# Order of the first loads, the layer norm and the folded-weight products at the start of a two-layer block

**Profiler page.** The page is one execution under the profiler, slowest core; times in us unless marked ns, Lnnn a source line. Parts: engine busy times, 40 slices in busy tenths (PEclk is TensorE's granted clock), DMA queues, the critical chain, the costliest instruction groups (busy, mean ns, idle before and its releaser), DMA issues.

```text
span 148.0 us, 3132 instructions; the slowest of 8 cores (146.9 to 148.0 us)
## 1 busy us (share of the span) xinstructions
PE 135.3 (91%) x1091; PEld 118.2 (80%) x1091; DVE 99.5 (67%) x346; ACT 84.7 (57%) x180; POOL 47.4 (32%) x80
## 2 busy tenths in 40 slices
PE   6978999999999999999975997999999998989971
PEld 4757998988999999999944996878787877678631
DVE  0567988895655678765557889768795959592121
ACT  3045877465418453347957455858676874738640
POOL 8441360691679702000676144020510213000000
PEclk9999999999999999999999569999999999999999
DMA  3999970000000000077039112012003000000001
GB/s 124 234 261 315 324 292 9 0 2 0 4 0 2 0 4 0 0 213 213 7 96 319 53 35 52 4 41 48 4 2 86 4 0 0 0 4 0 0 20 55
DMA packets 3395, 10.47 MB, mean 71 GB/s; under 512 B 650, under 2 KB 1276, under 8 KB 2996
## 3 DMA queue, kind: packets, MB, share of 16 engines
q1 hardware_dynamic: 3072, 10.17, 23.2%
q10 hardware_dynamic: 308, 0.10, 0.3%
HBM read 5.75 MB, written 0.26 MB: 41 GB/s over the span
## 4 chain that ended last, share of the span: by engine, by line
PE 62%; DVE 17%; ACT 5%; DMA 5%; POOL 4%; issue 4%; SPq 1%; DVEq 0%; ACTq 0%; POOLq 0%
PE banks L1027 60%; DMA experts<-experts_dram 5%; DVE junk L970 4%; DVE actT L886 2%; DVE kz L948 2%; POOL ln L604 1%; DVE zs L825 1%; ACT experts L450 1%; PE banks L1229 1%; ACT W1s L405 1%; POOL W1s L608 1%; DVE gt L813 1%; ACT hp L432 1%; DVE carry L827 1%; POOL zl L630 1%
## 5 line engine op out<-in xcount | busy, mean ns | idle before, releaser
L970 DVE CUSTOM_DVE_ANT_0 junk<-banks,mask 128x384 f32<-128x384 f32 x64 | 31.6, 553 | 3.0 <-PE banks L1027 2.6
L528 ACT ACTIVATE sil<-banks,pack 128x384 f32<-128x384 f32 (+1 forms) x32 | 16.9, 527 | 20.5 <-PE banks L1027 20.5
L1027 PE MATMUL banks<-xh,W1s 128*128 128x384 f32 (+1 forms) x128 | 25.4, 320 | 1.3 <-POOL W1s L608 1.1
L450 ACT ACTIVATE experts<-banks 128x512 f32<-128x512 f32 x32 | 18.2, 598 | 9.1 <-PE banks L1027 9.0
L886 DVE SCALAR_TENSOR_TENSOR actT<-banks,pack,sil 128x384 f32<-128x384 f32 (+1 forms) x32 | 17.2, 548 | 7.0 <-ACT sil L528 6.7
L1027 PEld LDWEIGHTS banks<-xh,W1s 128*128 128x128 f32 x128 | 19.5, 190 | 1.9 <-ACT xh L413 1.5
L1027 PE MATMUL banks<-experts,actT 128*128 128x128 f32 x160 | 20.4, 276 | 0.0
L1027 PEld LDWEIGHTS banks<-experts,actT 128*128 128x128 f32 x160 | 19.4, 191 | 0.2 <-issue 0.2
L871 DVE SCALAR_TENSOR_TENSOR x_tok<-banks,w,x_tok 128x128 f32<-128x128 f32 x40 | 11.8, 345 | 4.5 <-PE banks L1027 3.8
L1027 PE MATMUL banks<-xl,W1s 128*128 128x384 f32 (+1 forms) x64 | 14.6, 309 | 0.0
L608 POOL TENSOR_TENSOR W1s<-experts,W1s 128x512 fp32r<-128x512 f32 x7 | 9.1, 1307 | 16.0 <-ACT W1s L405 16.0
(11 more groups left out here) (212 smaller groups left out, 249.6 us busy)
## 6 DMA issues: line engine op xcount, KB each, us to landing
experts<-experts_dram SPq DMA_DIRECT2D x8, 384.0 KB, 11.9
W1s<-kz SPq DMA_DIRECT2D x1, 1536.0 KB, 7.0
W1s<-W1s SPq DMA_DIRECT2D x1, 1536.0 KB, 7.0
pack<-pack_dram SPq DMA_DIRECT2D x1, 1028.0 KB, 15.0
W1s<-ks SPq DMA_DIRECT2D x8, 78.0 KB
pack<-pack_dram SPq DMA_DIRECT2D x1, 578.5 KB, 10.3
x_tok<-x_dram SPq DMA_DIRECT2D x1, 320.0 KB, 5.0
rcount<-rcount_dram SPq DMA_DIRECT2D x1, 320.0 KB, 12.4
```

The costliest lines, as they stand in the source:

```text
L450: S.activation(pT[:, n % 8, :], bank[score_bank(n)[0]], ACT.Exp, bias=e_["otherm"] if PARTS[i // 2] == "other" else 0.0).then_inc(p_ready, 1)
L528: S.activation(sil[:, u % 2, 0:n], bank[2 * (u % 2)][:, 0:n], ACT.Silu, bias=b1[:, j, e:e + 1]).then_inc(sil_ready, 1)
L970: V.tensor_tensor_reduce(junk[:, 2 * (n % 2) + m, :].rearrange("p (k n) -> p k n", k=3), scores[:, :, m * P:(m + 1) * P], mask1[:, tile, : ...
L1027: return pe.matmul(o, l, r_, start=first, stop=last, **k)
```

**Starting point.**

| what | value |
|---|---|
| median of three runs | 150.68 us (150.5 to 151.4) |
| the profiled execution | 149.88 us; its span on the slowest core, 148.0 us |
| TensorE busy | 135.3 us (91%) |
| VectorE busy | 99.5 us (67%) |
| ScalarE busy | 84.7 us (57%) |
| GpSimd busy | 47.4 us (32%) |
| granted TensorE clock, mean of a core | 0.969 to 0.977 |

**Reference program.**

```python
xn = _layernorm(x, axis=-1)
x = x + _L0_attn_ref(xn, ...) + _L0_ffn_ref(xn, ...)
xn = _layernorm(x, axis=-1)
x = x + _L1_attn_ref(xn, ...) + _L1_ffn_ref(xn, ...)

def _L0_attn_ref(...):
    Q = x @ WQ.T
    K = x @ WK.T
    invQ = Q @ Winv.T
    invK = K @ Winv.T
    fwd_r = Q @ V_b * jnp.cumsum(K @ W_b, axis=1)
    inv_r = jnp.cumsum(invK @ V_b, axis=1) * (invQ @ W_b)
    ...
    return out @ WO.T

def _L0_ffn_ref(...):
    logits = xf @ Wr + br
    topk_val, topk_idx = jax.lax.top_k(logits, K)
    h = jnp.einsum('nd,edh->enh', xf, W1) + b1[:, None, :]
    a, g = jnp.split(h, 2, axis=-1)
    act = jax.nn.silu(a) * g
    out_e = jnp.einsum('enh,ehd->end', act, W2) + b2[:, None, :]
    ...
```

**Modification.** W1 of expert 0 gets a transfer and a semaphore of its own, issued between the two token transfers; the rest of expert 0 (its W2) follows where the whole expert stood. VectorE normalises the first three tiles right behind their own moments and takes the moments of the other five after that. GpSimd makes the low part of expert 0 only when the first tiles are normalised. The inverse products move from behind the first expert's hidden products to between the two groups of router logits of the second expert, into another bank of PSUM; ScalarE copies them out one activation later. The zero products ahead of the first transposes go from 23 to 14, those behind them from 2 to 3.

```diff
--- before.py
+++ after.py
@@ -33,7 +33,7 @@
 NX = NO + ST
 CHUNKS = ((0, 3), (3, 5))
 R_AT = (4, 2)
-WARM = (23, 2)
+WARM = (14, 3)
 LN2_AT = 5
 QK_AT = E - 1
 X2B = (6, 3)
@@ -266,6 +266,7 @@
 
 
         xo_in, xh_ready, xn2h_ready = sem("xo_in"), sem("xh_ready"), sem("xn2h_ready")
+        first_in = sem("first_in")
         x_in, early_in, pack0_in, pack1_in = sem("x_in"), sem("early_in"), sem("pack0_in"), sem("pack1_in")
         small_in, rcount_in, b1_in = sem("small_in"), sem("rcount_in"), sem("b1_in")
         expert_in = [sem(f"expert_in{e}") for e in range(E)]
@@ -347,9 +348,11 @@
         @block.sync
         def _(sp):
             sp.dma_start(x[:, LN1[0], :], a["x"][:, LN1[0], :]).then_inc(x_in, 16)
+            sp.dma_start(experts[:, 0, 0:2 * HF], a["experts"][0][:, 0:2 * HF]).then_inc(first_in, 16)
             sp.dma_start(x[:, LN1[1], :], a["x"][:, LN1[1], :]).then_inc(xo_in, 16)
             for e in range(E):
-                sp.dma_start(experts[:, e, :], a["experts"][e]).then_inc(expert_in[e], 16)
+                part = slice(0 if e else 2 * HF, 2 * HF + 2 * D)
+                sp.dma_start(experts[:, e, part], a["experts"][e][:, part]).then_inc(expert_in[e], 16)
                 if e == 1:
                     sp.dma_start(pack0[:, 0:B1], a["pack0"][:, 0:B1]).then_inc(pack0_in, 16)
                 if e == 3:
@@ -401,7 +404,7 @@
                 S.activation(xn2T[:, cols[c]], bank[X2B[c]][:, 0:width[c]], ACT.Copy).then_inc(xn2T_ready, 1)
 
             def high(e):
-                act.wait_ge(expert_in[e], 16)
+                act.wait_ge(expert_in[e] if e else first_in, 16)
                 S.activation(W1h[e], experts[:, e, 0:2 * HF], ACT.Copy).then_inc(w1h_ready, 1)
 
             def xT_out(c):
@@ -475,9 +478,9 @@
                 act.wait_ge(pack0_in, 16)
                 S.activation(bb[:, 0:1], w["bias_b"], ACT.Identity, scale=w["al_bi"], bias=w["bias_b"]).then_inc(bb_ready, 1)
                 act.wait_ge(set1_ps, 1)
-                S.activation(w["vb"][:, R:2 * R], bank[4][:, 0:R], ACT.Copy)
-                S.activation(w["wb"][:, R:2 * R], bank[4][:, R:2 * R], ACT.Copy)
-                S.activation(woT[:, :], bank[4][:, 2 * R:2 * R + D], ACT.Copy).then_inc(set1_sb, 1)
+                S.activation(w["vb"][:, R:2 * R], bank[6][:, 0:R], ACT.Copy)
+                S.activation(w["wb"][:, R:2 * R], bank[6][:, R:2 * R], ACT.Copy)
+                S.activation(woT[:, :], bank[6][:, 2 * R:2 * R + D], ACT.Copy).then_inc(set1_sb, 1)
                 act.wait_ge(bb_ready, 1)
                 S.activation(bb[:, 1:2], w["bias_t"], ACT.Identity, scale=w["al_tri"], bias=bb[:, 0:1]).then_inc(bb_ready, 1)
 
@@ -531,7 +534,7 @@
                             xh_out(1)
                             xT_out(1)
                             high(2)
-                        if u == 2:
+                        if u == 3:
                             weights_out()
                     if c == 0 and e == 1:
                         others()
@@ -609,6 +612,7 @@
                                  ALU.subtract).then_inc(w1l_ready, 1)
 
             root(LN1[0], 1)
+            pool.wait_ge(xn_ready, 1)
             low(0)
             root(LN1[1], 2)
             low(2)
@@ -780,10 +784,9 @@
             dve.wait_ge(x_in, 16)
             link(statistics(*CHUNKS[0]))
             variance(LN1[0])
+            normalise1(0)
             dve.wait_ge(xo_in, 16)
-            statistics(CHUNKS[0][1], NX - 1)
-            normalise1(0)
-            link(statistics(NX - 1, NX))
+            link(statistics(CHUNKS[0][1], NX))
             variance(LN1[1])
             x_low(0)
             normalise1(1)
@@ -1049,9 +1052,9 @@
             def inverses():
 
                 pe.wait_ge(pack0_in, 16)
-                mm(bank[4][:, 0:R], w["Winv"], w["wb"][:, 0:R])
-                mm(bank[4][:, R:2 * R], w["Winv"], w["vb"][:, 0:R])
-                pe.transpose(bank[4][:, 2 * R:2 * R + D], w["WO"], ident).then_inc(set1_ps, 1)
+                mm(bank[6][:, 0:R], w["Winv"], w["wb"][:, 0:R])
+                mm(bank[6][:, R:2 * R], w["Winv"], w["vb"][:, 0:R])
+                pe.transpose(bank[6][:, 2 * R:2 * R + D], w["WO"], ident).then_inc(set1_ps, 1)
 
             def logits(c):
                 pe.wait_ge(xT_ready, c + 1)
@@ -1263,9 +1266,9 @@
                     hidden(c, e)
                     if c == 0 and e == 0:
                         transposes1(1)
-                        inverses()
                     if c == 0 and e == 1:
                         logits(0)
+                        inverses()
                         logits(1)
                     if e == R_AT[c]:
 
@@ -1305,7 +1308,7 @@
                         pe.wait_ge(shift_sb, 1)
                         wk.run(layer1, EARLY_STEPS)
                     if c == 0 and e == 1:
-                        pe.wait_ge(set1_sb, 1)
+                        pe.wait_ge(expert_in[0], 16)
                     if c == 0 and e == 2:
                         folded()
                         pe.wait_ge(lg_used, 1)
```

**Effect.** The edit cost 0.67% of the run time.

The changed kernel takes 151.87 us (median of 20 runs, 150.76 to 152.72) against 150.68 us for the kernel before (median of 20, 150.1 to 152.09). The ratio is 1.0067, with a 95% interval of 1.0048 to 1.0087. It is slower by 1.0 us by the ratio (1.2 us by the medians), where a gain of 0.2 us was forecast. The profiled execution took 151.1 us.

The account below looks back on a forecast made before the run. TensorE was taken to set the pace from the second expert's start at 14.60 us, itself set by a VectorE chain. -0.9 us there and +0.7 us for the inverse products gave -0.2 us: 150.4 us, range 149.6 to 151.1 us.

Parts of the forecast that it names:

- a gain of 0.2 us: Whole kernel: 0.9 us sooner start of the second expert against 0.7 us for the inverse products; no change that matters.
- The start at 14.60 us should become about 13.7 us.: TensorE's first hidden product of the second expert, released by a VectorE chain, was to start at about 13.7 us.
- the other tokens as the last thing to come, near 8 us: Start of the kernel: the other tokens, landing at 6.19 us before, were to land near 8 us after the change.
- 0.9 us was counted: Other tokens' root on GpSimd: to start near 9.7 us instead of 10.60 us, 0.9 us sooner.
- landing of W1, near 5.8 us: Start of the kernel: W1 of expert 0 was to land near 5.8 us; expert 0 landed at 8.67 us before.
- cost about 0.7 us: Five inverse products of some 0.14 us each, moved from TensorE's wait into its gapless stretch, were to cost about 0.7 us.
- the way to lose over 1%: Fewer warm-up products and idle time leave TensorE at its lower clock into the second expert: 152.2 us; chance 0.07.
- The predicted 1.8 us: Second expert on TensorE at the lower clock: 3.5 us of work at half speed was to add 1.8 us.
- The sum itself: Whole kernel: -0.9 + 0.7 = -0.2 us, so 150.4 us.

**Why the prediction was wrong.**

"Landing" below is the time at which VectorE takes up the first three token tiles; "start of the second expert" is TensorE's first hidden product of that expert; "folded products" are those of the weights alone behind it; a core's span runs from its first to its last instruction.

**The main cause.** With W1 of expert 0 at second place in the load queue, ahead of the other tokens, the first token tiles land later, and on some cores much later, and the new order of the work hands that lateness on without slack. With only these two transfers swapped back the kernel took 150.08 us, ratio 0.9996 (0.9964 to 1.0028), where the changed kernel has 1.0067 (1.0048 to 1.0087) and, repeated, 1.0070; the slowest core's span was 148.21 us, against 149.02 to 149.20 us in the kernels with W1 second that were measured with it or later. In profiled executions the first tiles landed at 4.76 us in the mean and 6.08 us at the latest with W1 second (32 cores), and at 4.39 and 5.60 us with the other tokens second (24 cores). When all later transfers of the queue waited for them, they landed at 3.40 to 3.95 us. The transfers behind them are thus the reason for most of the scatter. Of the loss of 1.0 us in the repeated measurement, 0.7 us lie in the slowest core's span; 0.3 us lie outside the spans (time of a run less its longest span) and go with the number of zero products.

**The step that failed: "The start at 14.60 us should become about 13.7 us."** The prediction worked this out from the rows of one core, on which the first tiles had landed at 3.61 us, the earliest of the eight cores, and counted on the other tokens as the last thing to come, near 8 us. On the slowest core of the changed kernel the first tiles landed at 5.97 us. There the other tokens were not the bound: VectorE took up their moments at 9.66 us, with no wait. From the landing on, moments, root, normalising, the other tokens' moments, their root and their normalising stand in one row on VectorE and GpSimd, followed by the low part of expert 1 and the gate product, 9.5 us long, and the second expert started at 15.47 us. In the mean of the cores it started at 14.35 us, against 14.32 us before: no gain, where 0.9 us was counted.

For an early landing the gain exists and is larger than forecast. Tiles landed at 3.61 us on one core of each kernel: the second expert started there at 14.60 us before and at 13.12 us after, 1.48 us sooner, and the folded products behind it began at 21.30 and 20.35 us. But such a core does not set the time. The prediction's landing of W1, near 5.8 us, was within the range (ScalarE took it up at 5.30 to 7.26 us over the cores), and the start of the second expert did not wait for it.

**Why the kernel before did not suffer from it.** There GpSimd took the second root behind the low part of W1, that waited for W1's landing, and ScalarE took up W1 between 7.49 and 8.73 us on all cores. Also, where the first tiles came late, four of the five moments of the other tokens ran while GpSimd took the first root. A landing at 5.01 us gave a start at 14.04 us; after the change a landing at 5.11 us gave 14.72 us. What looked like a wait to be removed was the slack that covered a scattering transfer.

**The inverse products: "cost about 0.7 us".** These products of the weights were moved out of a wait of TensorE into its stretch without waits. The mechanism was right in the trace and the size a little off: the stretch from the second expert's start to the folded products grew from 6.70 to 7.23 us on every core, 0.53 us. With them put back alone the mean of the cores fell by 0.37 us. The slowest core (149.19 +- 0.22 against 149.20 +- 0.10 us) and the ratio, 1.0068 (1.0032 to 1.0104), show no gain, but are too wide to rule out one of 0.4 us; what they cost in the time is not settled.

**The clock.** The prediction named it as the way to lose over 1%. The granted clock did fall: on core 1 of the changed kernel TensorE stood idle for 2.56 us ahead of the first transposes and was then granted 0.83 in the mean from 5 to 15 us, that is partly the lower of its two levels, 1.2 GHz, where the kernel before had 1.00 on all cores. The Trainium skill, "TensorE: Matmul & The Clock Gate", Part 1, says that the throttled state is the default and that activity releases it; the trace agrees, with 1.00 again over the gapless stretch from 20 us on. In the changed kernel the low clock came on three late cores and cost nothing up to the second expert: the start lies 9.50 us behind the landing there and 9.51 us on a core at full clock, because TensorE waits for VectorE at that place. There is little room behind this: with the inverse products put back, one core had its first eight products with the high part of the tokens at the lower clock and started 9.64 us behind the landing. With 23 and 2 zero products back the kernel took 150.87 us, ratio 1.0039 (1.0007 to 1.0072), with a full clock and an unchanged 9.52 us. About 0.3 us of that gain lies outside the cores' spans, where the runs show it (1.86 against 2.17 us) but not its reason.

The loss that the prediction feared is real where the low clock reaches the second expert. When all later transfers waited for the first tiles, the other tokens came late; two of the eight profiled cores began the second expert at the lower clock and lost 1.55 and 1.81 us. The predicted 1.8 us matches by luck: 3.5 us of work at half speed would add 3.5 us, while the trace has about 2.2 us of hidden products that took 4.0 us. The sum itself also has a small slip: 150.68 less 0.2 is 150.48, not 150.4 us.

**What is left of the change.** With both the order of loads and the inverse products back, the mean span of the cores is 0.30 us below the kernel before, and the time is the same (ratio 1.0010, 0.9977 to 1.0043). W1 in its own transfer, the first tiles normalised ahead and the fewer zero products are not told apart in this.

**What stays open.** Why W1 delays the first tiles more than the other tokens do was not tried. Its transfer has rows (bytes in one piece per partition) of 2,048 bytes instead of 2,560, 256 KB instead of 320 KB in all, and another place in memory, and the cores moved 222 GB/s instead of 250 GB/s from 3 to 5 us. The Trainium skill, "DMA: Bandwidth & Descriptors", section "Latency and other measured facts", gives the access latency of the memory as 0.2 us on average and 2 us at high load. The landings with W1 second scatter by 2.5 us while eight cores load at once, which is of that size, but no run here tells latency from rate.

**What to carry to other kernels.**

Read the start of a kernel on every core, not on the slowest alone: the landing of the first tiles spread over 1.4 us before and 2.5 us after the change, and the latest one set the time once nothing covered it. Before you move a stage ahead to remove a wait, ask which scattering arrival that wait covered, and how long the chain behind the arrival becomes once nothing else stands in it. Ask too what the transfer that you put second does to the first: here the choice between two transfers at second place was worth 1.0 us on the slowest core.

**What the runs showed of the hardware.**

- A first transfer of 192 KB landed at 3.40 to 3.95 us when nothing was issued behind it on its queue until then, and at 3.45 to 6.08 us with others issued 0.45 us behind it.
- 14 and 3 instead of 23 and 2 zero products added 0.2 to 0.3 us outside the spans of the cores (2.04 to 2.17 us against 1.80 to 1.86 us), in all five kernels with the one number against both with the other. The reason is open.
- Four products at the lower clock took 1.48 us instead of 0.93 us and moved nothing where the engine waited behind them anyway. Where no wait stood behind them, in the kernel whose later transfers waited for the first tiles, the lower clock cost 1.55 and 1.81 us on two cores.
